# Gathers bounded to ten columns ahead of VectorE's low parts, in a graph and LSTM kernel

## The diff under test

A gather for column n waited until `s_low` reached n + 1, that is until low part n - 16 was done, which is when its row buffer is free. It now waits for n + 1 + 16 - 10, that is for low part n - 10. The 16 row buffers stay.

```diff
         CHECKED = 5
+        ROWS_AHEAD = 10
         VISITS = COLUMNS // HOTS
...
             def gather(n, b, j):
                 if j == 0:
                     hold(e, s_passed, s_ends, b * 16 + 16)
-                e.wait_ge(s_low, n + 1)
+                e.wait_ge(s_low, n + 1 + RING - ROWS_AHEAD)
                 e.indirect_dma_start(
                     out=rows[j % RING][:, :], out_offset=None, in_=table[:, :],
                     in_offset=bass.IndirectOffsetOnAxis(ap=ends[:, b, j, 0:1], axis=0),
```

## What the kernel has to compute

```python
x = x + gnn(layernorm(x), (src, dst))      # graph layer
x = x + lstm(layernorm(x)[None])[0]        # LSTM over the nodes

def gnn(x, edge_index):
    src, dst = edge_index
    agg = segment_sum(x[src], dst, num_segments=6250)
    h = relu((x + agg) @ W1 + b1)
    return relu(h @ W2 + b2)
```

## Where the time went without the edit

| what | value |
|---|---|
| median of 3 runs | 2691.81 us (2689.66 to 2693.51) |
| profiled execution | 2694.72 us, span 2693.1 us |
| TensorE matmul busy (PE) | 2506.3 us, 93% |
| VectorE busy (DVE) | 2148.1 us, 80% |
| ScalarE busy (ACT) | 1577.1 us, 59% |
| GpSimd busy (POOL) | 1027.3 us, 38% |
| gathers (L823) | 800, 853.4 us, mean 1067 ns, from 187.5 to 1332.3 us |
| low parts (L1030) | 800, 269.3 us and 256.3 us in two groups |
| high parts (L864) | 800, 458.3 us, mean 623 ns |

### Profiler output for the unedited kernel

How to read it: one execution, slowest core, us unless ns; L and a number is a source line. 1 busy time by engine, 2 the same in 40 slices (tenths; PEclk the granted TensorE clock), 3 DMA queues, 4 the chain that set the end, 5 groups by cost and what they waited for, 6 DMA issues and landing times. The chain is left out here.

```text
span 2693.1 us, 47816 instructions
## 1 busy us (share of the span) xinstructions
PE 2506.3 (93%) x10746; PEld 1838.7 (68%) x10747; DVE 2148.1 (80%) x5785; ACT 1577.1 (59%) x3986; POOL 1027.3 (38%) x1018
## 2 busy tenths in 40 slices
PE   7978999999999989999979989999997999989996
PEld 6865787778888868877756666666664555555554
DVE  7757888888888878888848877777776777778886
ACT  5645555555555555555446646666564777757775
POOL 1127777777777767777610000000000000023332
PEclk9988999999999999999989999999998999999999
DMA  9647988888888878888777747777776565499995
GB/s 243 190 134 235 283 269 262 253 276 268 271 270 268 269 232 273 262 254 255 226 203 203 190 123 236 238 237 239 241 239 174 167 167 167 122 238 253 254 254 137
DMA packets 194203, 611.10 MB, mean 227 GB/s; under 512 B 41822, under 2 KB 47966, under 8 KB 164394
## 3 DMA queue, kind: packets, MB, share of 16 engines
q1 hardware_dynamic: 120432, 370.08, 46.2%
q0 software_dynamic: 73712, 240.39, 31.8%
HBM read 468.71 MB, written 141.62 MB: 227 GB/s over the span
## 5 line engine op out<-in xcount | busy, mean ns | idle before, releaser
L823 POOL DMA_INDIRECT kept<-ln_table,kept x800 | 853.4, 1067 | 276.5 <-issue 214.5
L1518 PE MATMUL acc<-shared,state 128*125 128x512 f32 x2244 | 775.2, 416 | 61.6 <-DVE state L1814 46.2
L864 ACT ACTIVATE shared<-kept 128x512 fp32r<-128x512 f32 x800 | 458.3, 623 | 282.1 <-PE agg L917 143.4
L1518 PEld LDWEIGHTS acc<-shared,state 128*125 128x125 f32 x2244 | 401.3, 187 | 197.4 <-ACT acc L1449 64.8
L1359 POOL TENSOR_TENSOR out<-h,lx 125x512 f32<-125x512 f32 x50 | 64.5, 1291 | 1122.2 <-DVE h L1839 1122.2
L917 PE MATMUL agg<-shared,onehot 128*125 128x512 f32 x1200 | 381.5, 413 | 18.2 <-DVE shared L1030 17.4
L1518 PE MATMUL acc<-W_low,state 128*125 128x512 f32 x800 | 316.6, 396 | 0.0
L1518 PE MATMUL acc<-last_high,state 128*125 128x512 f32 x748 | 298.4, 399 | 0.0
L1030 DVE TENSOR_TENSOR shared<-kept,shared 128x512 fp32r<-128x512 f32 x400 | 269.3, 692 | 25.5 <-ACT shared L864 19.5
L917 PEld LDWEIGHTS agg<-shared,onehot 128*125 128x125 f32 x1200 | 218.8, 190 | 76.6 <-issue 16.4
L1030 DVE TENSOR_TENSOR low_part<-kept,shared 128x512 fp32r<-128x512 f32 x400 | 256.3, 690 | 7.0 <-ACT shared L864 6.9
(11 more groups left out here) (235 smaller groups left out, 4302.8 us busy)
## 6 DMA issues: line engine op xcount, KB each, us to landing
xg<-total_rows SPq DMA_DIRECT2D x100, 896.0 KB
xg<-gate_rows SPq DMA_DIRECT2D x88, 896.0 KB
gate_rows<-gout SPq DMA_DIRECT2D x200, 224.0 KB
total_rows<-total SPq DMA_DIRECT2D x50, 896.0 KB
kept<-ln_table,kept POOLq DMA_INDIRECT x800, 5.0
lx<-x_rows POOLq DMA_DIRECT2D x50, 250.0 KB, 7.5
out_dram<-out POOLq DMA_DIRECT2D x50, 250.0 KB, 2.9
held<-in_x_dram SPq DMA_DIRECT2D x25, 448.0 KB
```

Source lines behind the costliest of these rows:

```text
L823: e.indirect_dma_start(out=rows[j % RING][:, :], out_offset=None, in_=table[:, :], in_offset=bass.IndirectOffsetOnAxis(ap=ends[:, b, j, 0: ...
L864: e.activation(high[j % PARTS][:, :], rows[j % RING][:, :], ACT.Copy).then_inc(s_high, 1)
L1518: m = e.matmul(acc[n][0:L, :], stationary[:, k, :], weights[k][:, n * PAIR:(n + 1) * PAIR], start=begins, stop=(k == K - 1), skip_group_ch ...
```

## On the chip

New time over old: 1.0055, so slower.

The changed kernel takes 2708.41 us (median of 10 runs, 2700.16 to 2712.66); the kernel before takes 2691.12 us beside it (2689.25 to 2697.13). The ratio is 1.0055 with a 95% interval of 1.0043 to 1.0068: slower, by about 17 us. The profiled execution took 2708.42 us, with a span of 2706.8 us.

A forecast was written before the change was run, and what follows sets the result against it. The prediction took TensorE to set the pace in the graph stage, with only GpSimd's waiting moved. Held gathers summed to near zero on the path, at most a few us, giving 2692.5 us, range 2687 to 2702.

The forecast's parts named there:

- TensorE sets the pace of the ordinary blocks: Graph stage: TensorE is busy for all 300 us from 600 to 900 us, GpSimd for 234, VectorE for 269.
- the new bound lies at the edge of what is used: GpSimd's gathers lead VectorE's low parts by nine or ten columns, not sixteen, so a bound of ten would rarely hold.
- the held gathers are won back or absorbed, with a sum near zero: Graph stage: delays of held gathers add near zero on the path, at most a few us from late landings.
- two gathers held by 0.8 us together: One block: gather 443 at the block boundary starts about 0.6 us later, one other about 0.2 us.
- a slack of 1.6 us: Gather 443 lands near 811.3; ScalarE takes its column near 812.9, so about 1.6 us are left.
- The rival that the prediction named: GpSimd has no slack over a block; 0.8 us reach TensorE in some 43 blocks, 34 us, 2726 us; slower: 0.21.

## Review

### Why the prediction was wrong

**The main cause.** The bound leaves the ordinary blocks at TensorE's pace and takes one gathered column from GpSimd's reserve (mean lead 9.8 columns before, 8.8 after). The reserve (the columns already gathered and not yet used) is spent at seven blocks whose edges need an extra column, one more than the 16 of every block: there GpSimd waits for a small load and issues no gather for 6.6 to 8.7 us before the change, 7.0 to 9.3 us after. What the reserve does not cover reaches TensorE. With the extra columns left out, bounds of sixteen and ten took 2662.32 us and 2662.23 us, so none of the loss of 17 us was left. With them kept and the small load issued four gathers earlier, which cut the stop to about 1.6 us with a bound of sixteen and to between 1.6 and 4.0 us with ten, the two bounds took 2666.57 us and 2668.51 us.

**That TensorE sets the pace of the ordinary blocks, and the new bound lies at the edge of what is used: right.** TensorE was busy for 300.0 of 300 us in the middle of the stage before and after. A bound of eleven gave 2696.72 us, a bound of ten 2708.41 us, a bound of nine 2742.63 us: the edge is between ten and nine for the ordinary blocks, where TensorE fell to 291.5 of 300 us.

**That the held gathers are won back or absorbed, with a sum near zero: this is the step that failed.** The prediction followed one ordinary block, found two gathers held by 0.8 us together and a slack of 1.6 us behind them (by ScalarE's row, four high parts in 2.19 us from 811.62, it is 1.4 us), and took that for the whole stage. For an ordinary block the outcome was right: the bound held one gather, another than the two foreseen, by 0.46 us in 12 of 18 blocks, and those 18 blocks took 402.0 us against 401.5 us before. Two things were missed. First, the bound does not only delay the few gathers that it holds. It cuts the greatest lead from eleven columns to ten, and the lead of all gathers of an ordinary block falls with it, by one column in the mean, so that the reserve is also smaller where a stop begins (eight columns at each of the seven, against nine at four of them before). ScalarE's waits for rows grew from 123.5 us to 223.5 us. Second, the slack was that of an ordinary block. The sum had no term for the blocks with an extra column, though the profile of before showed seven loads of that kind, with 28.9 us of waiting at six of them:

```profile
POOL rows_x L836 <- DMA slab_x<-edges: 28.9, 6, 5.6
```

The missing term, by the traces, is 11.3 us over those places. GpSimd begins its stops there 4.8 us later in all and they are 3.4 us longer in all.

**The rival that the prediction named was half right.** It said that the kernel ends slower because GpSimd has no slack to win back what the bound takes, and put 34 us on it, 0.8 us in each of 43 blocks. The direction was right. In the trace of before its premise seems to hold: sixteen gathers take 17.4 us and their gaps 4.9 us, together 22.3 us, exactly TensorE's block, as some gathers take 1.44 us in place of 0.95 us. But where the lead is low, GpSimd is faster: in the blocks behind a stop it took 16 gathers in 20.9 to 22.5 us, with a median of 21.3 us, and by the start of the next block without a stop the lead was back at nine columns. And no ordinary block paid: over 18 of them it was 402.0 us against 401.5 us. At a bound of nine each of these blocks pays about 0.9 us (417.8 us over the same 18), so the rival's kind of loss begins one column further down.

**How one late column becomes an idle TensorE.** VectorE takes the first three low parts of the next block and then the sum `hin` of this one, in that order. At the first extra column after the change, ScalarE waited 2.58 us for rows, VectorE 2.52 us for ScalarE's high part, and TensorE 2.87 us for `hin`; before the change TensorE did not wait for `hin` there. The Trainium skill, page "TensorE: Matmul & The Clock Gate", says under its engine queue depths that VectorE's and ScalarE's queues are strictly first in, first out. The traces agree: `hin` came behind that third low part in both kernels, and after the change VectorE stood idle for 2.52 us ahead of the low part without taking `hin` first.

**The length of the stop.** The small load of 128 edges (128 partitions of 8 bytes) took 3.9 to 5.4 us from issue to landing before, median 4.3 us, and 4.5 to 5.6 us after, median 5.2 us. The Trainium skill, page "DMA: Bandwidth & Descriptors", section "Anatomy of one DMA — SWDGE (gpsimd) path", gives about 2.0 us plus the bytes over 436e3 per us, which for these 1,024 bytes is an estimate of 2.0 us. The trace does not agree: in this stage, with the DMA engines busy 85% of the time, the load took about twice that at the least (3.9 us), and the measurement decides.

**What stays open.** Why the kernel before stops at a lead of eleven in its trace and the kernel without extra columns rises to sixteen, both with blocks of 22.29 us, is not settled; gathers that stretch beside VectorE's operations are seen in the traces, and that this holds the lead is only argued. The stops grew by 3.4 us with a longer landing of the small load, and no run tells chance from the changed timing there; with a bound of nine they were 52.6 us in all, near the 51.6 us of before, so a tighter bound does not lengthen them as a rule. A bound of eleven was still about 4 us slower than sixteen, for which no trace shows a cause. Of the 17.3 us between the medians, the pair of traces holds 13.7 us.

### What to carry to other kernels

How far a producer runs ahead is not to be judged in the steady part, where a smaller lead looks free: look for the rare places where the producer stops, and compare the length of the stop with the lead that is left. Between stops the lead is rebuilt, but only up to the bound, and never beyond it. And where such a stop is a wait for a small load, try issuing that load earlier before adding depth: it gave 25.6 us here (2692.16 to 2666.57 us), more than the 17 us that lie between the bounds of sixteen and ten.

### What the runs showed of the hardware

- A gather of 128 rows by indirect DMA takes GpSimd 0.95 us plus a gap of 0.30 us when undisturbed, and 1.35 to 1.45 us at some places where VectorE's operations follow each other without a break. The Trainium skill, page "SBUF — State Buffer", section "Who interferes with whom", says that VectorE and GpSimd share one pair of ports, and that a VectorE operation with two inputs in that memory contends with GpSimd's reads; by that rule the low parts (two such inputs) may stretch a gather. The trace of before agrees in part. Of the gathers of one block (783 to 806 us), three of the four that took 1.37 to 1.45 us had a low part that began about 0.5 us into them. But two others that lay within a run of low parts took 0.95 and 1.11 us, and the fourth long one, of 1.43 us, lay beside the addition of `b2r` to `late`, which has only one such input.
- Leads of 9.8 and 14.8 columns, and both with gathers that sum to 17.4 us a block, gave the same 22.29 us: a rhythm between two engines can fill up all idle time of the faster one, so its busy time says little about how fast it could go. Behind a stop the same GpSimd took 16 gathers in as little as 20.9 us.
